# Unread bf16 products between the stages of a two-layer transformer kernel, and one logits group moved behind two projections

### Which function is being tuned?

```python
x = layernorm(x + attention(x))        # 16 heads of 8 channels, 2 sequences of 1024; projections of rank 32
x = layernorm(x + moe(x))              # 8 experts 128->512->128, top-2 gates, capacity 640, plus a shared expert
x = layernorm(x + mixer(x))            # selective scan: 256 inner channels, 16 states, conv of 4 taps
x = layernorm(x + coupling(x))         # 3 cycles of a small 4-layer net, and a global net on the mean
def moe(x):                            # the part around which the change works most
    logits = x @ router_w                                        # 8 columns
    combine, dispatch = top2_gating(logits, capacity)            # places by cumulative sums over tokens
    expert_in = einsum('nec,nh->ech', dispatch, x)
    hmid = silu(einsum('ech,ehf->ecf', expert_in, w1) + b1)
    y = einsum('nec,ech->nh', combine, einsum('ecf,efh->ech', hmid, w2) + b2)
    return y + 0.1 * (silu(x @ sw1 + sb1) @ sw2 + sb2)
```

### What does the change do?

PE's stream is changed, and nothing else. A helper `stay_awake(n, dst)` issues n bf16 products of 96 rows, 128 columns of weights and 512 moving columns into a PSUM bank that nobody reads before it is written anew; its operands are `ident_b` and `sel`. It stands at 13 places with 100 products in all: 32 between attention and the gating, 8 ahead of the first slots, 32 around the first two transpositions of the second norm, 18 behind those of the third, 10 ahead of `back(2)`. Two of the places have a wait of their own: ahead of the 8 products PE waits for all of GpSimd's scatter DMAs (`scattered`, the count for which SP waits too before it loads the slots), and ahead of the 18 for the first group's variance of the second norm (`ln_var` of 5). And `logits(1)` moves from ahead of `project(2)` to behind `project(3)`.

```diff
+            def stay_awake(n, dst):
+                for _ in range(n):
+                    t.matmul(dst, ident_b[0:96, :], sel[:, 0:4, :].rearrange("p s n -> p (s n)"), start=True, stop=True)
+
...
             pe.wait_ge(s_("ffn_loaded"), 5 * 16)
             pe.wait_ge(s_("pv_copied"), UNITS + 1)
+            stay_awake(14, bank[6])
             x1_T(0)
             x1_T(1)
             logits(0)
+            stay_awake(6, bank[6])
             spread_recip(1, bank[5:7])
-            logits(1)
+            stay_awake(2, bank[7])
             project(2, bank[7])
             project(3, bank[5])
+            logits(1)
+            stay_awake(8, bank[6])
             x1_T(2)
             x1_T(3)
+            stay_awake(2, bank[6])
             logits(2)
             logits(3).then_inc(s_("logits_done"), 1)
...
             pe.sem_inc(s_("ye_done"), 1)
+            pe.wait_ge(s_("scattered"), 2 * NT * 16)
+            stay_awake(8, bank[7])
             slots_T(0, 16)
...
+            pe.wait_ge(s_("ln_var"), 5)
+            stay_awake(18, bank[7])
             x2_T(0)
+            stay_awake(8, bank[7])
             x2_T(1)
+            stay_awake(6, bank[7])
             pe.wait_ge(s_("mixer_loaded"), 6 * 16)
             pe.wait_ge(s_("x_turned"), NCH + 2)
...
                 last.then_inc(s_("xT_done"), 1)
+                stay_awake((8, 8, 2, 0)[c], bank[7])
             pe.wait_ge(s_("net_loaded"), NET_LOADS * 16)
...
                 layer4(i, 1)
+            stay_awake(10, bank[7])
             back(2)
             back(3)
```

### Where does the old version spend its time?

The page is one execution under the profiler, slowest core; times in us unless marked ns, Lnnn a source line. Parts: engine busy times, 40 slices in busy tenths (PEclk is TensorE's granted clock), DMA queues, the critical chain, the costliest instruction groups (busy, mean ns, idle before and its releaser), DMA issues.

```text
span 966.1 us, 12148 instructions
## 1 busy us (share of the span) xinstructions
PE 743.8 (77%) x3564; PEld 300.2 (31%) x3564; DVE 742.3 (77%) x1187; ACT 471.0 (49%) x550; POOL 394.9 (41%) x511
## 2 busy tenths in 40 slices
PE   5369999999999999968659980864667766678682
PEld 3112222222222222345547770321222222224211
DVE  3589999999999999656002215878999999998658
ACT  2237777777777777724113322694333323331452
POOL 3526633223332233005714543008987787670000
PEclk8769999999999999967969995866999999899896
DMA  5652122122221123120123413023544434420122
GB/s 125 217 194 55 54 54 55 49 55 54 54 53 49 55 55 87 41 63 22 53 55 116 126 52 101 1 93 130 192 156 151 153 128 157 150 88 0 44 72 59
DMA packets 57430, 83.77 MB, mean 87 GB/s; under 512 B 16211, under 2 KB 35078, under 8 KB 57382
## 3 DMA queue, kind: packets, MB, share of 16 engines
q1 hardware_dynamic: 44450, 66.19, 22.3%
q0 software_dynamic: 9472, 11.09, 4.0%
q10 hardware_dynamic: 3460, 5.89, 1.8%
HBM read 63.58 MB, written 16.16 MB: 83 GB/s over the span
## 4 chain that ended last, share of the span: by engine, by line
PE 39%; DVE 35%; issue 12%; POOL 5%; DMA 4%; ACT 3%; SPq 1%; DVEq 0%; ACTq 0%; POOLq 0%
DVE arena L1029 13%; PE pair L1436 10%; PE pair L1424 7%; PE pair L1515 7%; DVE arena L1288 7%; DVE arena L1282 5%; PE pair L1605 4%; PE pair L1616 4%; POOL slot_x_d L639 3%; POOL arena L703 1%; DVE xnum L283 1%; DVE ln_stats L271 1%; PE pair L1665 1%; DVE arena L1347 1%; DVE xT L1348 1%
## 5 line engine op out<-in xcount | busy, mean ns | idle before, releaser
L1029 DVE TENSOR_REDUCE arena<-pair 128x1 f32<-128x512 f32 x512 | 327.1, 685 | 20.4 <-PE pair L1426 16.0
L753 ACT ACTIVATE arena<-pair 128x1024 f32<-128x1024 f32 x256 | 248.2, 1021 | 94.3 <-PE pair L1436 94.2
L703 POOL TENSOR_TENSOR arena<-arena 128x1024 f32<-128x1024 f32 x64 | 149.8, 2350 | 47.4 <-DVE arena L1282 43.1
L1282 DVE TENSOR_TENSOR_SCAN arena<-pair,arena 128x1024 f32<-128x1024 f32 x64 | 145.7, 2277 | 2.6 <-POOL arena L703 2.6
L908 ACT ACTIVATE pair<-arena,alog 128x1024 f32<-128x1024 f32 x64 | 71.5, 1118 | 148.3 <-DVE arena L1282 148.3
L1515 PE MATMUL pair<-arena 128*32 128x512 f32 x1024 | 136.4, 605 | 0.6 <-ACT arena L753 0.6
L1723 PE MATMUL pair<-arena,ident 128*128 128x512 f32 x256 | 127.8, 623 | 11.7 <-DVE arena L1294 11.7
L1436 PE MATMUL pair<-arena 99*128 99x512 bf16 x512 | 134.8, 386 | 0.1
L1424 PE MATMUL pair<-arena 64*128 64x512 bf16 x256 | 102.6, 401 | 31.7 <-DVE arena L1029 23.0
L1426 PE MATMUL pair<-arena 64*128 64x512 bf16 x256 | 102.7, 401 | 0.0
L1714 PE MATMUL pair<-arena,sel 96*128 96x512 bf16 x128 | 40.4, 398 | 72.1 <-DVE arena L1288 67.0
(11 more groups left out here) (260 smaller groups left out, 927.2 us busy)
## 6 DMA issues: line engine op xcount, KB each, us to landing
arena<-b_rows_d SPq DMA_DIRECT2D x64, 512.0 KB, 3.6
arena<-in_L_ffn_w SPq DMA_DIRECT2D x16, 256.0 KB, 2.8
arena<-q_parts_d SPq DMA_DIRECT2D x32, 96.0 KB
arena<-q_parts_d POOLq DMA_DIRECT2D x32, 96.0 KB, 2.4
arena<-k_parts_d SPq DMA_DIRECT2D x32, 96.0 KB
arena<-xT SPq DMA_DIRECT2D x12, 256.0 KB
slot_x_d<-zero ACTq DMA_DIRECT2D x4, 645.0 KB, 8.6
arena<-slot_x_d SPq DMA_DIRECT2D x8, 322.5 KB
```

The lines of the kernel that those rows point to most:

```text
L703: g.tensor_tensor(dBu[:, k % HRING, :], du[:, q, :], Bs[:, k % HRING, :], ALU.mult)\
L753: sc.activation(probs[:, kt % NPROB, :], st_pair[kt % 2][:, :], ACT.Exp, scale=SCALE)\
L1029: v.reduce_max(mx[:, mslot, n // 2, n % 2:n % 2 + 1], ring_bank[item % 3], AX).then_inc(s_("ring_read"), 1)
L1282: v.tensor_tensor_scan(hh[:, k % HRING, :], dA_pair[k % 2][:, :], dBu[:, k % HRING, :], 0.0, ALU.mult, ALU.add)\
```

### What were the times without the change?

| | us |
|---|---|
| median of 3 runs | 969.28 (967.48 to 969.31) |
| the profiled execution, whole | 967.76 |
| its span, first to last instruction | 966.1 |
| PE busy | 743.8 (77%) |
| DVE busy | 742.3 (77%) |
| ACT busy | 471.0 (49%) |
| POOL busy | 394.9 (41%) |

### Faster or slower?

Faster: a run takes 0.66% less time than it did.

| | before | changed |
|---|---|---|
| median of 5 runs of each on one chip, us | 968.41 (967.48 to 969.31) | 962.19 (961.26 to 964.18) |
| ratio, with its 95% interval | | 0.9934 [0.9923, 0.9944] |
| the profiled execution, whole, us | 967.76 | 961.26 |
| its span, us | 966.1 | 959.6 |
| mean granted clock, of full | 0.899 | 0.925 |

PE is busy for 13.6 us longer, and the kernel is 6.2 us faster. The forecast was 962.5 us in a range of 958.5 to 968.0.

What follows compares the result with a forecast made beforehand. Bound: short, late PE work on the chain at four joins, at half speed after idling. Terms 2.7 + 1.0 + 1.9 + 1.0 + 0 = 6.6 us gave 961.2 profiled, 962.7 by median, said 962.5; range 958.5 to 968.0.

Steps and rivals of the forecast that it cites:

- Attention to gating: Join from the attention's end to GpSimd's scatters: spread, projections and last logits run at higher clock, 2.7 us won.
- The open part: Last part before gating: if the clock falls in PE's idling before x1_T(2), 2.2 us won; if it stays, 4.5 us.
- The bound that I had seen in GpSimd's sum: Before the scatters: GpSimd's 4.15 us sum runs beside the gating until 438.5, limiting the held-clock gain to 3.6 us.
- The term of the move: Attention to gating: logits(1) no longer ahead of the projection brings 1.73 us, whatever the clock.
- First slots: Before the first expert: 2.2 us won if the clock has risen by its up products, otherwise -0.2; middle 1.0 us.
- Second norm and mixer: The mixer's first product, u_in(0), takes 1.88 us for 3.75 us, on the chain: 1.9 us won.
- Third norm: Third norm and net: layer 1 goes from 2.70 to 1.98 us, x3_T(3) gains 0.3 us: 1.0 us won.
- End: 10 products before back(2), where VectorE reads it without a wait: nothing won, nothing lost.
- held throughout: Rival: clock survives the idling before x1_T(2) and is up before the first expert; 9.0 us won, 960.3 us; chance 0.15.
- No change: Rival: clock falls at about 420 despite the 14 products, between transpositions and narrow logits; 966.4 to 970.3 us; chance 0.12.
- Held only at the first place: Rival: clock held after the attention but comes and goes in the second and third norm; 3.2 us won, 966.1 us; chance 0.15.
- The slower rival: 96-row products of a nearly empty table do not raise a low clock, becoming pure delay; +4.4 us, 973.7 us; chance 0.08.

Runs made afterwards that it cites:

- the two kernels with 14 products: Changed kernel with 14 for 8 products before the first norm's third transposition and 4 either side of the mixer's first delta product: 962.46 us; with start filling too: 960.38 us.
- the kernel with more products late: Changed kernel with 14 for 8 products ahead of the first norm's third transposition and 4 on either side of the mixer's first delta product: 962.46 us, ratio 0.9924.

### Why was the prediction right?

**Attention to gating: said 2.7, measured 3.09.** Relative to the attention's end (0.85 us later in this execution), VectorE's residual sum came 2.8 us earlier, not 3.2: its scaling, which stands behind an operation that waits for a DMA, started at 426.01, 0.35 us later by that measure. The open part went between the ends that I had set. I expected the clock to fall in PE's idle time before the third transposition (last logits 3.42 us) or to be held throughout (1.85). It survived 2.2 us of idling and fell 2.5 us later, while PE worked (3.08 us). The argument for a fall in the idle time rested on a misread row: the stretch from 578.70 to 580.60 shows the full clock through 1.9 us of idling. The clock fell right behind it, at about 580.7, and in the changed kernel it lasted through some 5 us of idling at the same place (PE's work ended at 574.2, the fall came at about 579.4). The bound that I had seen in GpSimd's sum (3.6 us) was right: the two kernels with 14 products met it and won 3.3 and 3.8; in the changed kernel itself L1095 took 0.33 us, so the bound wasn't reached. The term of the move, 1.73, measured 1.81 alone.

**First slots: said 1.0, measured 2.16.** The middle of -0.2 and 2.2 was the average of two outcomes, not a thing that happens. Five other profiles won most or all of it, like this one; two won nothing. A better forecast would have given the two values with a chance for each.

**Second norm and mixer: said 1.9, measured 2.2.** The first product gave 1.8 us; the rest is the turns of chunks 2 and 3 directly behind, 1.04 us for 1.61, which I had named and left unpriced.

**Third norm: said 1.0, measured 1.22. End: said 0, measured 0.**

**The sum** of the terms was 6.6 us and that of the joins, measured, 8.7. The profiled time still came out at 961.26 where the sum gave 961.2, because stretches that the change doesn't touch were 2.2 us longer here, among them the second product of B and C, 6.68 us for 5.35, at the low clock. So the closeness of the profiled time is luck: two misses of some 2 us cancelled. The ratio, 6.4 us by 0.9934 (5.4 to 7.5), does agree with the sum of 6.6, as it should where the middle between two outcomes was forecast and several executions are taken together. The mechanism, short work on the chain run at the full clock for the price of unread products, is what the profile shows at all four joins.

**The rivals.** The profiled execution lies nearer to held throughout than to the forecast: the clock did survive the wait before x1_T(2) and was up before the first expert, and the joins won 3.09, 2.16, 2.23 and 1.22 us where this rival had 3.6, 2.2, 2.0 and 1.2. Its time of 960.3 didn't come because of the stretches elsewhere, and the medians above say that not every execution is like this one. No change is out: the clock was full from 420 to 426. Held only at the first place is out too, since the gain at the second and third norm is there, and its mechanism, that transpositions don't speak for the clock, is refuted for f32. The slower rival was the most useful one. Its condition, that the added products leave a low clock low, is false for 96 rows and true for 32. Its price was too low there: I said +4.4 us, and the kernel lost 8.8 by the medians, because at the first join not only the move's gain was used up: cold products pushed every step behind them, 4.4 us in place of 1.0. Had the helper taken 32 rows of the same table, the change would have made the kernel 1% slower.

### What carries over to other kernels?

Unread products ahead of short, late work on TensorE are worth their place where a stretch at the full clock ends in a few us of idling and the work behind is on the chain. Give them many rows (96 were enough and 32 were not; what lies between was not tried), price them at the low clock against the moment at which the next real product is due, and look for what then becomes late next: with more products it was GpSimd's sum here, which a small VectorE operation had to wait for. And do not read one profiled execution as the kernel: where a step hangs on the moment at which the clock changes, it has more than one outcome.

### What did the runs show that I had not expected?

The rows of a product matter. With 32 rows in the added products PE stayed at 0.50 through 29 us of unbroken work (417 to 446); with 96 rows it was at 1.00 up to 436, though it had more idle time.

Transpositions raise the clock: from 0.50 to 1.00 within 27 of them, 4.75 us.

The moment of the change differs between executions of the same instructions. The idling before a fall differs too: at the end of the experts the clock lasted 2.0 us of it in the kernel before and 5.2 in the changed one. Ahead of the first slots the clock rose between 490 and 492 us in the changed kernel, less than 5 us after its first added product (487.19), and only between 499 and 500 us, more than 11 us after it (488.14), in the kernel with more products late. In the changed kernel it was full from 14 to 20 us, in the kernel before, whose instructions there are the same, low; the first projections took 9.24 and 10.17 us. The Trainium skill, page "TensorE: Matmul & The Clock Gate", section "Part 1: The HAM clock gate", says that the warm-up is a matter of time and not of a number of products, and that it varies between runs. The variation these traces confirm; that PE's time at work alone does it, the products of 32 rows refute. The stretches, before and then changed:

```profile
14.00:20.00 6.00, 5.58 (x8) 2.37 (x9) 2.00 (x4) 1.69 (x3) 4.02 (x6) 0.50 0.11 15
```

```profile
14.00:20.00 6.00, 4.92 (x7) 2.22 (x8) 1.87 (x6) 1.69 (x3) 4.12 (x6) 1.00 0.10 15
```
